# One ScalarE copy of 768 columns in place of two of 384 to seed a place of PSUM

### What is the reference?

```python
h = relu(layernorm(x))                                   # 128 graphs, 128 nodes, 64 features
mask = adj > 0
hid = relu((h @ W1a)[:, :, None, :] + (h[:, :, None, :] - h[:, None, :, :]) @ W1b + b1)
x = x + einsum('bjkh,bjk->bjh', hid, mask) @ W2 + mask.sum(-1)[..., None] * b2
x = x + einsum('bnm,bmf->bnf', adj, relu(layernorm(x))) @ W3.T
```

### Which lines change?

The seed writes both banks of a place in one copy of 2 x 2 x 192 columns. It waits for the second bank's sum of the place's previous user, where the first bank's copy waited for the first bank's. TensorE waits once for the place, not once per bank. Semaphore `seeded` counts places.

```diff
@@ TensorE, step
+                            pe.wait_ge(seeded, b * REGULAR + i + 1)
                             for bank_ in range(BANKS):
-                                pe.wait_ge(seeded, (b * REGULAR + i) * BANKS + bank_ + 1)
                                 dst = [(s, slot(place(u, i), s)) for s in range(PER_BANK * bank_, PER_BANK * (bank_ + 1))]
                                 gather(dst, parts, hot).then_inc(gathered, 1)
@@ ScalarE
-            def seed(to, src, bank_):
-                return nc.scalar.copy(slots[to][:, bank_], src.unsqueeze(1).broadcast_to([N, PER_BANK, H]))
+            def seed(to, src):
+                return nc.scalar.copy(slots[to], src.unsqueeze(1).unsqueeze(1).broadcast_to([N, BANKS, PER_BANK, H]))
@@ ScalarE, step
                         if i == 0:
                             act.wait_ge(p_ready, b + 1)
+                        if i in (0, 1) and exists(b - 1):
+                            act.wait_ge(summed, b * REGULAR - 1 + i)
                         if i == 2 and exists(b - 1):
                             act.wait_ge(relu_row_ready, b)
-                        for bank_, consumed in enumerate((half_summed, summed)):
-                            if i in (0, 1) and exists(b - 1):
-                                act.wait_ge(consumed, b * REGULAR - 1 + i)
-                            if i == 3:
-                                act.wait_ge(consumed, b * REGULAR + 1)
-                            seed(place(u, i), P[:, u % 2, :], bank_).then_inc(seeded, 1)
+                        if i == 3:
+                            act.wait_ge(summed, b * REGULAR + 1)
+                        seed(place(u, i), P[:, u % 2, :]).then_inc(seeded, 1)
```

More of the change, by code:

```diff
@@ L633, in step @@
                             wait_apart(act, loop_summed, first + k + 1)
-                            seed(place(u, CHUNKS), P[:, u % 2, :], 0)
-                            seed(place(u, CHUNKS), P[:, u % 2, :], 1).then_inc(loop_seeded, 1)
+                            seed(place(u, CHUNKS), P[:, u % 2, :]).then_inc(loop_seeded, 1)
                         wait_apart(act, loop_summed, first + n + 1)
```

### What did one profiled run look like?

The page is one execution under the profiler, slowest core; times in us unless marked ns, Lnnn a source line. Parts: engine busy times, 40 slices in busy tenths (PEclk is TensorE's granted clock), DMA queues, the critical chain, the costliest instruction groups (busy, mean ns, idle before and its releaser), DMA issues.

```text
span 858.4 us, 26682 instructions
## 1 busy us (share of the span) xinstructions
PE 819.5 (95%) x8242; PEld 707.1 (82%) x8243; DVE 829.9 (97%) x2908; ACT 798.2 (93%) x2241; POOL 631.8 (74%) x1164
## 2 busy tenths in 40 slices
PE   3779999999999999999999999999999999999996
PEld 2447888888888888888888888888888888898885
DVE  6989999999999999999999999999999999999993
ACT  4768999999999999999999999999999999999993
POOL 0855877778777777877787778777877778777873
PEclk9689999999999999999999999999999999999998
DMA  9800000000000000000000000000000000000000
GB/s 338 316 1 2 2 14 20 21 15 20 21 20 8 21 21 21 13 21 21 20 9 21 19 21 15 20 21 20 8 20 21 21 13 21 21 20 9 22 5 23
DMA packets 26704, 27.54 MB, mean 32 GB/s; under 512 B 3520, under 2 KB 24512, under 8 KB 25536
## 3 DMA queue, kind: packets, MB, share of 16 engines
q1 hardware_dynamic: 25488, 25.37, 8.7%
q10 hardware_dynamic: 1072, 0.43, 0.2%
HBM read 21.59 MB, written 4.19 MB: 30 GB/s over the span
## 4 chain that ended last, share of the span: by engine, by line
PE 74%; DVE 15%; ACT 4%; issue 3%; DMA 1%; POOL 1%; SPq 0%; ACTq 0%; POOLq 0%; DVEq 0%
PE ring L400 42%; DVE acc L804 9%; PE ring L428 7%; PE prep L457 4%; PE prep L465 3%; PE post L494 3%; PE post L500 3%; PE post L487 3%; PE post L488 3%; PE prep L463 2%; PE prep L468 1%; DVE scratch L732 1%; ACT ring L561 1%; PE post L492 1%; DMA x_all<-x_nbf_dram 1%
## 5 line engine op out<-in xcount | busy, mean ns | idle before, releaser
L561 ACT COPY ring<-P 128x384 f32<-128x384 f32 x1024 | 463.3, 501 | 27.5 <-DVE acc L804 21.4
L804 DVE SCALAR_TENSOR_TENSOR acc<-ring,acc 128x384 f32<-128x384 f32 x896 | 488.2, 545 | 0.6
L400 PE MATMUL ring<-PQ,onehot_space 128*128 128x192 f16 x4096 | 426.2, 247 | 6.9 <-ACT ring L561 3.5
L400 PEld LDWEIGHTS ring<-PQ,onehot_space 128*128 128x128 f16 x4096 | 322.4, 99 | 58.6 <-issue 14.6
L914 POOL TENSOR_TENSOR row_space<-row_space 128x192 f32<-128x192 f32 x256 | 155.4, 607 | 84.2 <-ACT row_space L599 72.8
L900 POOL TENSOR_SCALAR start<-P,spare 128x192 f32<-128x192 f32 x128 | 135.2, 1057 | 68.8 <-ACT P L611 68.0
L790 DVE TENSOR_SCALAR onehot_space<-mask_all 128x512 f16<-128x512 f16 x512 | 150.2, 295 | 0.0
L428 PE MATMUL ring<-PQ,owner 128*128 128x384 f16 (+1 forms) x512 | 94.2, 307 | 0.0
L400 PE MATMUL ring<-PQ,onehot_row 128*128 128x192 f16 x768 | 84.3, 246 | 0.6 <-DVE onehot_row L847 0.5
L599 ACT ACTIVATE row_space<-ring 128x576 f32<-128x576 f32 x128 | 82.6, 645 | 0.7 <-PE ring L400 0.7
L939 POOL TENSOR_TENSOR PQ<-P,PQ 128x192 f16<-128x192 f32 x128 | 74.5, 582 | 2.7 <-ACT P L611 2.7
(11 more groups left out here) (138 smaller groups left out, 1440.2 us busy)
## 6 DMA issues: line engine op xcount, KB each, us to landing
onehot_space<-adj_kbj_dram SPq DMA_DIRECT2D x8, 1024.0 KB, 17.5
adj_again<-adj_kbj_dram SPq DMA_DIRECT2D x128, 64.0 KB, 2.0
x_all<-x_nbf_dram SPq DMA_DIRECT2D x8, 512.0 KB, 18.3
out_dram<-x_all SPq DMA_DIRECT2D x32, 128.0 KB, 1.9
consts<-consts_dram SPq DMA_DIRECT2D x1, 192.0 KB, 2.5
scratch<-w1a_dram ACTq DMA_DIRECT2D x2, 48.0 KB, 4.3
scratch<-w1b_dram ACTq DMA_DIRECT2D x2, 48.0 KB, 7.0
scratch<-b_dram ACTq DMA_DIRECT2D x1, 96.0 KB, 10.2
```

Source lines behind the costliest of these rows:

```text
L400: last = nc.tensor.matmul(to, hot(s), parts[:, part, H:2 * H], start=False, stop=(part == 1), skip_group_check=True)
L561: return nc.scalar.copy(slots[to][:, bank_], src.unsqueeze(1).broadcast_to([N, PER_BANK, H]))
L804: return nc.vector.scalar_tensor_tensor(sums, slots[to][:, bank_], 0.0, start[:, :, :] if first else sums, ALU.max, ALU.subtract if first ...
```

### How long did it take before?

| | |
|---|---|
| time, median of 3 runs | 856.82 us (856.74 to 861.05) |
| the profiled execution's own time | 860.45 us |
| its span in the profile | 858.4 us |
| busy DVE, PE, ACT, POOL | 829.9, 819.5, 798.2, 631.8 us |
| PE's share of the chain that ended last | 74% |
| DVE's share of that chain | 15% |
| mean granted TensorE clock | 0.983 |
| first and last start of a seed | 55.5 and 840.4 us |

### Did it help?

Change in run time: +5.7%.

| | before | after |
|---|---|---|
| time, median of 10 runs | 856.6 us (854.06 to 862.82) | 906.01 us (904.36 to 907.07) |
| ratio | | 1.0567, 95% interval 1.0542 to 1.0592 |
| profiled execution, its span | 860.45, 858.4 us | 905.08, 903.0 us |
| busy DVE, PE, ACT, POOL | 829.9, 819.5, 798.2, 631.8 us | 858.8, 824.7, 762.7, 608.4 us |
| share of PE, DVE in the chain that ended last | 74%, 15% | 23%, 50% |

The account below looks back on a forecast made before the run. DVE, almost without gaps, was taken as the limit, tied with a two-graph loop of about 12.3 us against 12.26: 0.1 us per pair, 64 pairs, 6 us slower, against 851 us otherwise; forecast 863 us, 80% between 855 and 882.

Parts of the forecast that it names:

- ScalarE isn't the limit, and its saving buys little: ScalarE's seed copies: one of 768 columns about 790 ns against 910 to 960 a pair, some 0.5 us less a graph.
- The copy for the second place of a graph (i = 1) starts only at the end of the previous graph's last sum: Place gathered at 403.12: its copy starts when DVE's sum ends at 402.68, ends near 403.5, and PE waits 0.4 us.
- The last regular gather of a graph ends about 0.3 us later: PE's last regular gather: relu and four seeds move back about 0.35 us, so it ends near 406.55, not 406.27.
- a loop over two graphs then binds at 12.3 us: DVE, ScalarE and PE: first sum at 409.2, not 409.02; 6.5 plus 5.74 us against 12.26, 0.1 us more per pair.
- DVE's eight sums of a graph take 5.74 us: DVE's part of the two-graph loop, put at 5.74 us beside 6.5 us to the first sum.
- The other side: PE's last gather comes earlier, 2 us of DVE gaps and some interference vanish: 851 us; faster by over 0.5% had 0.08.

### Why was the prediction right about the sign and wrong about the size?

The forecast was 863 us, slower by 6 us, between 855 and 882. Measured were 906.01 us, 49.4 us more. The main cause is that one copy per place has to wait for the second bank's sum: with two copies kept and only this later wait put in, the kernel took 909.65 us where the old one took 863.67 beside it (ratio 1.0526, 1.0467 to 1.0585, against 1.0567 for the whole change). It costs twice: later ScalarE results move GpSimd's work onto DVE's one-hot builders, which get longer, and TensorE gets its seeds late, so that DVE waits. With GpSimd's work cut to 2 columns the change cost 26.6 us (842.94 to 869.54), so about half of the loss needs that work.

- ScalarE isn't the limit, and its saving buys little: right. Its busy time fell by 35.5 us on the page and the kernel got slower. The copy of 768 columns was estimated at 790 ns and took 815; from start to start a joined copy held ScalarE for 0.75 us and a pair for 0.82, so the saving was 0.07 us a place, not 0.12 to 0.15.
- The copy for the second place of a graph (i = 1) starts only at the end of the previous graph's last sum, and TensorE waits 0.4 us: right. The sum that ended at 402.72 released a copy at 402.75, TensorE sat idle 0.36 us in that graph by the profile, and its gathers began at 403.61.
- The last regular gather of a graph ends about 0.3 us later: the mechanism was right, the term too small. From the end of the last sum to the end of that gather's record it was 3.59 us (402.68 to 406.27); after, 4.09 (402.72 to 406.81), 0.5 more.
- This brings the next graph's first sum 0.2 us later, and a loop over two graphs then binds at 12.3 us: this is where the path went wrong. The 12.26 us that the loop was weighed against is the mean over the whole kernel, longer pairs included; the pair whose rows it used took 12.12 (403.17 to 415.29), so that its own two terms (6.52 and 5.74 us) gave 0.14 us a pair or 9 us in all, not 6. In the pair read, the first sum followed the last one of the graph before as closely as ever (408.90 to 409.39, with the statistics between them, as 402.68 to 403.17 before). TensorE's lateness showed in the middle of a graph, at the third place's first sum, 0.31 us in a pair. In the changed kernel it showed at the first sum once GpSimd's work was cut, 21.7 us in 720.
- DVE's eight sums of a graph take 5.74 us: the step that failed most. That stretch was taken from the old timeline (403.17 to 408.91) as if DVE's instructions had fixed lengths. After, it was 6.06 us (402.84 to 408.90) in one graph, with the wait in it, and 6.23 (409.39 to 415.62) in the other, which had no wait and only longer steps. The other graph of the old pair took 5.77 us (409.02 to 414.79), so the eight sums of two graphs went from 11.51 to 12.29 us: the 0.78 us by which the pair got longer, all in the term that was taken as fixed. With the later wait alone, a builder of 128x512 took 346 ns for 296 and DVE had no gaps to speak of: 717.46 us busy in 720.
- The other side, in which gaps and some interference vanish and the time is 851 us: interference was named, but with the wrong sign. It grew for DVE, and the last gather of a graph came later, as said.

How the interference works is shown in part. Before, GpSimd's `start`, the initial value of a graph's sums, took 1057 ns in the mean and up to 1.22 us beside a builder of usual length; after, 936 ns beside builders that were longer. The Trainium skill, "SBUF — State Buffer", section "Who interferes with whom", says that the two engines share a pair of ports as a lock, taken by tensor_scalar in its faster modes, and "Issue order, not op shape, decides who blocks." By that, a shift of some tenths of a microsecond can move the cost from one engine to the other, and the trace agrees: GpSimd's busy time fell by 23.4 us (631.8 to 608.4) while DVE's rose by 28.9. The same section of the Trainium skill says that the one that comes second is fully blocked while the first holds the ports. Here DVE's comparison `from_first`, started at 410.64, lost 0.15 us beside GpSimd's two row sums of 0.59 us each, and its record ends at 411.03, 0.06 us after that of the first sum (410.97), which fits. Which of the two had the lock in a given overlap can't be read from the rows: where GpSimd's `start` meets the three row builders, its record starts 0.03 us ahead of theirs in both kernels (407.08 before, 413.55 after), and the longer record is once GpSimd's (1.22 us before, 0.94 after) and once DVE's (0.38 before, 0.54 after).

The second place (i = 1) costs more than the other three together, but it is not the only one: with it alone joined the kernel took 898.42 us (ratio 1.0395), and with it split again and the other three joined 886.4 us (ratio 1.0214), where the old kernel took 863.67.

### What carries over to other kernels?

Joining two instructions joins their waits: the first half starts when the last input of the second is there, and its consumer starts when the second half is done. On an engine that isn't the limit the saved overhead buys little, and the lost early start is paid by the engines that are. Where the limiting engine has neighbours whose work can lengthen its instructions, a shift in time alone changes its busy time; a timeline before can't be used with fixed durations, and which instructions run side by side after the change belongs to the prediction.

### What did the runs show of the hardware?

- The same 2908 DVE instructions cost 829.9 and 858.8 us of busy time in two kernels that differ only in how and when ScalarE seeds and TensorE is released. A builder of 128x512 f16 took 281 ns with GpSimd's work cut (busy 277.62 us of 720), 296 before, 309 after and 346 with the later start (all in 100 to 820 us); a sum read from PSUM took 545 to 551 ns in all of them.
- Cutting seven of GpSimd's instructions to 2 columns made the kernel before faster by 1.3% (ratio 0.9866, 0.9844 to 0.9887), though GpSimd had only 1% of the chain that ended last.
- A ScalarE copy across two PSUM banks took 815 ns for 768 columns, where two of 384 took 501 each; from start to start the joined copy held ScalarE for 0.75 us (408.92 to the relu's start at 409.67), two single ones for 0.82 (four from 403.97 to the next instruction's start at 405.62).
